# The local head's values kept 16 wide, and one product for each tile of the attention's result

### What is the reference?

```python
h = layer_norm(x, norm1_g, norm1_b)
q, kv = h @ Wq.T, h @ Wkv.T              # 8 heads of 16; k = v = kv
lout = local_attn(q0, k0, v0)            # head 0: softmax over 3 windows of 32 keys, times v0
qs = softmax(q, axis=-1) * 16 ** -0.5    # heads 1 to 7
ks = softmax(k, axis=tokens)
ctx = einsum('bhnd,bhne->bhde', ks, v)
gout = einsum('bhnd,bhde->bhne', qs, ctx)
x = x + concat(lout, gout) @ Wproj.T + bproj
```

### What was edited?

The local head's values stay 16 wide: they are turned back from rows 0 to 15 of the turned query `qcm`, where they stand as keys (job V0). The weights multiply them in 16 products of 16 output rows, which go to four groups of PSUM partitions (job O0), and ScalarE copies the outcome over rows 0 to 15 of `qcm`. The mixed matrix gets the local part of Wproj in its first 16 rows, with `bproj` added to the rows of the second head, whose entries sum to one for each token, so that one product gives a result tile. GpSimd no longer adds the bias to the residual, and scales the weights two tiles at a time with a broadcast factor.

```diff
-        bproj_row = sb("bproj_row", [P, P])
+        bproj_head = sb("bproj_head", [P, P])
...
-        wvwT = sb("wvwT", [P, P], scope=early)
...
+                    sp.wait_ge(S["bordered"], 2)
+                    sp.dma_start(bproj_head[HD:2 * HD, :], bproj.rearrange("(a c) -> a c", a=1).to_broadcast([HD, P])).then_inc(rest_loaded, 16)
...
-                    def values_through_output():
-                        pe.wait_ge(loaded, 16 * N_LOADS)
-                        pe.matmul(wvw_out, rawv[:, :], wprojT[0:HD, :], start=True, stop=True).then_inc(combined, 1)
...
+            pta = sb("pta", [P, BT, P], scope=ph)
+            ptb = sb("ptb", [P, BT, P], scope=ph)
...
-            vw = [sb(f"vw{r}", [P, BT + 1, P], scope=ph) for r in range(3)]
+            v0 = [sb(f"v0{s}", [P, BT + 1, HD], scope=ph) for s in range(2)]
...
-                     (1, "S2"), (1, "S3"), (1, "MIX"), (0, "VW0"), (0, "VW1"), (0, "VW2"), (0, "KT0"), (0, "KT1"), (2, "Y0"), (2, "Y1")]
+                     (1, "S2"), (1, "S3"), (2, "O0"), (1, "V0"), (1, "MIX"), (0, "KT0"), (0, "KT1"), (2, "Y0"), (2, "Y1")]
             JOBS = [[name for part, name in ORDER if part == which] for which in range(3)]
             PART = {name: part for part, name in ORDER}
 
-            BY_ACT = [["HT0", "HT1", "VW0", "VW1", "VW2", "KT0", "KT1"], ["EKT0", "EKT1", "QST0", "QST1"], ["PT0", "PT1", "PT2", "PT3"]]
+            BY_ACT = [["HT0", "HT1", "KT0", "KT1"], ["EKT0", "EKT1", "QST0", "QST1", "V0"], ["PT0", "PT1", "PT2", "PT3", "O0"]]
...
-                    def values(name, c):
-                        for k, j in enumerate(range(c * CT, min((c + 1) * CT, BT + 1))):
-                            ins = pe.matmul(bank(n, name)[:, k * P:(k + 1) * P], hcm[:, j * P:(j + 1) * P], wvwT[:, :],
-                                            start=True, stop=True)
+                    def turn_values(name):
+                        emptied(pe, "QST1", now)
+                        for j in range(BT + 1):
+                            ins = pe.transpose(bank(n, name)[:, j * HD:(j + 1) * HD], qcm[now % 2][0:HD, j * P:(j + 1) * P], ident[0:HD, 0:HD])
+                        return ins
+
+                    def local(name):
+                        emptied(pe, "PT3", old)
+                        emptied(pe, "V0", old)
+                        for t in range(2):
+                            for m in range(BT // 2):
+                                o = bank(n, name)[m * WIN:m * WIN + HD, t * P:(t + 1) * P]
+                                pe.matmul(o, v0[old % 2][:, 2 * m + t, :], pta[:, 2 * m + t, :], start=True, stop=False, skip_group_check=True)
+                            for m in range(BT // 2):
+                                o = bank(n, name)[m * WIN:m * WIN + HD, t * P:(t + 1) * P]
+                                ins = pe.matmul(o, v0[old % 2][:, 2 * m + t + 1, :], ptb[:, 2 * m + t, :], start=False, stop=True,
+                                                skip_group_check=True)
                         return ins
...
-                        emptied(pe, f"PT{2 * c + 1}", old)
-                        emptied(pe, "VW2", old)
+                        emptied(pe, "O0", old)
                         for t in range(CT):
                             j = c * CT + t
-                            o = bank(n, name)[:, t * P:(t + 1) * P]
-                            pe.matmul(o, qcm[old % 2][:, WIN + j * P:WIN + (j + 1) * P], mixs[old % 2][:, :], start=True, stop=False)
-                            pe.matmul(o, pta[:, j, :], vw[old % 3][:, j, :], start=False, stop=False)
-                            ins = pe.matmul(o, ptb[:, j, :], vw[old % 3][:, j + 1, :], start=False, stop=True)
+                            ins = pe.matmul(bank(n, name)[:, t * P:(t + 1) * P], qcm[old % 2][:, WIN + j * P:WIN + (j + 1) * P],
+                                            mixs[old % 2][:, :], start=True, stop=True)
...
+                    job("O0", local)
+                    job("V0", turn_values)
                     job("MIX", mix)
-                    job("VW0", values, 0)
-                    job("VW1", values, 1)
-                    job("VW2", values, 2)
...
-                    def values_out(c):
-                        done(act, f"VW{c}", new)
-                        if new >= 3:
-                            done(act, "Y1", new - 3)
-                        j = min((c + 1) * CT, BT + 1) - c * CT
-                        read(0, act.activation(vw[new % 3][:, c * CT:c * CT + j, :],
-                                               bank(n, f"VW{c}")[:, 0:j * P].rearrange("p (j c) -> p j c", c=P), ACT.Copy))
+                    def values_out():
+                        done(act, "V0", now)
+                        if now >= 2:
+                            done(act, "O0", now - 2)
+                        read(1, act.activation(v0[now % 2][:, :, :], bank(n, "V0")[:, 0:(BT + 1) * HD].rearrange("p (j c) -> p j c", c=HD), ACT.Copy))
+
+                    def local_out():
+                        done(act, "O0", old)
+                        done(act, "V0", old)
+                        for m in range(BT // 2):
+                            ins = act.activation(qcm[old % 2][0:HD, WIN + 2 * m * P:WIN + (2 * m + 2) * P],
+                                                 bank(n, "O0")[m * WIN:m * WIN + HD, 0:2 * P], ACT.Copy)
+                        read(2, ins)
...
-                            done(act, f"Y{m // 2}", old - 1)
+                            done(act, "O0", old - 1)
...
+                    if old is not None:
+                        local_out()
                     if now is not None:
                         weights(2)
                         weights(3)
                     if new is not None:
                         q_exp(2)
                         q_exp(3)
-                        values_out(0)
-                        values_out(1)
-                        values_out(2)
+                    if now is not None:
+                        values_out()
...
-                        ins.then_inc(S["u_raw"], 1)
-                        w(pool, "u_raw", now + 1)
-                        pool.tensor_tensor(u[now % 2][:, :, :], u[now % 2][:, :, :],
-                                           bproj_row[:, :].rearrange("p (a c) -> p a c", a=1).to_broadcast([P, BT, P]),
-                                           ALU.add).then_inc(S["u_ready"], 1)
+                        ins.then_inc(S["u_ready"], 1)
 
                     def normalise(m):
                         w(pool, "s_inv", 4 * now + m + 1)
-                        for j in (2 * m, 2 * m + 1):
-                            ins = pool.tensor_scalar(sm[now % 2][:, j, :], sm[now % 2][:, j, :], linv[:, j:j + 1], None, ALU.mult)
-                        ins.then_inc(S["s_ready"], 1)
+                        mine = sm[now % 2][:, 2 * m:2 * m + 2, :]
+                        pool.tensor_tensor(mine, mine, linv[:, 2 * m:2 * m + 2].rearrange("p (h a) -> p h a", a=1).to_broadcast([P, 2, SPAN]),
+                                           ALU.mult).then_inc(S["s_ready"], 1)
...
+                        w(pool, "u_ready", old + 1)
...
-                    if old is not None:
+                    if old is not None and n < BATCH - 1:
...
+                        if n >= BATCH - 1:
+                            add_down()
...
+                dve.memset(linear_rows[:, :], HD ** -0.5)
+                dve.memset(local_rows[:, :], 0.0)
+                dve.tensor_copy(ctxs[:, 0:HD], ident[:, 0:HD])
...
+                dve.memset(linear_rows[0:HD, :], 0.0)
+                dve.memset(local_rows[0:HD, :], 1.0)
...
-                        link(dve.tensor_scalar(kinv[:, :], kinv[:, :], HD ** -0.5, None, ALU.mult))
+                        link(dve.scalar_tensor_tensor(kinv[:, :], kinv[:, :], linear_rows[:, 0:1], local_rows[:, :], ALU.mult, ALU.add))
...
-                        read(1, dve.tensor_tensor(ctxs[:, :], bank(n, "CTX")[:, 0:P], cst[:, C_HEAD:C_HEAD + P], ALU.mult))
+                        read(1, dve.tensor_tensor(ctxs[:, HD:P], bank(n, "CTX")[:, HD:P], cst[:, C_HEAD + HD:C_HEAD + P], ALU.mult))
...
-                        read(1, dve.tensor_scalar(mixs[now % 2][:, :], bank(n, "MIX")[:, 0:P], kinv[:, 0:1], None, ALU.mult))
+                        read(1, dve.scalar_tensor_tensor(mixs[now % 2][:, :], bank(n, "MIX")[:, 0:P], kinv[:, 0:1], bproj_head[:, :],
+                                                         ALU.mult, ALU.add))
```

More of the change, by code:

```diff
@@ L185, in conv_attn_moe @@
         wqkT = sb("wqkT", [P, 2 * P], scope=early)
-        wvwT = sb("wvwT", [P, P], scope=early)
         wprojT = sb("wprojT", [P, P], scope=early)
         with ExitStack() as ph:
-            rawv = sb("rawv", [HD, P], scope=ph)
             rawu = sb("rawu", [P, CT, P], scope=ph)
@@ L206, in conv_attn_moe @@
             rest_loaded = sem("rest_loaded", ph)
-            combined = sem("combined", ph)
             high = sem("high", ph)
```

(59 more changed lines are left out.)

### What did one profiled run look like?

How to read it: one execution, slowest core, us unless ns; L and a number is a source line. 1 busy time by engine, 2 the same in 40 slices (tenths; PEclk the granted TensorE clock), 3 DMA queues, 4 the chain that set the end, 5 groups by cost and what they waited for, 6 DMA issues and landing times.

```text
span 818.1 us, 19815 instructions
## 1 busy us (share of the span) xinstructions
PE 737.2 (90%) x5201; PEld 627.8 (77%) x5201; DVE 596.5 (73%) x1935; ACT 469.1 (57%) x1254; POOL 469.6 (57%) x525
## 2 busy tenths in 40 slices
PE   2999999378999999976999999999989999999992
PEld 1343333167999999866889898999989999999991
DVE  3698898766899998748677776646535656688885
ACT  4445542157777777545665556676665555666661
POOL 1111211036688999955377775777777764466662
PEclk9999999878999999989999999999999999999996
DMA  7221120120000000000211112433323322356664
GB/s 194 101 73 52 52 76 0 50 88 1 2 2 2 2 2 2 2 0 1 78 55 53 54 53 69 111 83 83 85 77 93 105 78 67 118 151 174 176 186 132
DMA packets 56087, 56.86 MB, mean 70 GB/s; under 512 B 10149, under 2 KB 47669, under 8 KB 55605
## 3 DMA queue, kind: packets, MB, share of 16 engines
q1 hardware_dynamic: 46416, 37.89, 16.6%
q0 software_dynamic: 8448, 17.45, 6.3%
q10 hardware_dynamic: 1124, 0.34, 0.2%
HBM read 32.95 MB, written 22.69 MB: 68 GB/s over the span
## 4 chain that ended last, share of the span: by engine, by line
PE 57%; DVE 12%; ACT 4%; issue 4%; DMA 1%; POOL 1%; DVEq 0%; SPq 0%; POOLq 0%; ACTq 0%
PE bank L1485 10%; PE bank L1457 5%; PE bank L1470 5%; PE bank L1459 5%; PE bank L1458 5%; PE bank L753 3%; PE bank L1795 2%; PE bank L787 2%; PE bank L1442 2%; PE bank L1751 2%; PE bank L816 2%; PE bank L818 2%; PE bank L817 2%; PE bank L794 2%; PE bank L759 1%
## 5 line engine op out<-in xcount | busy, mean ns | idle before, releaser
L1388 POOL DMA_INDIRECT mixed<-yt,sidx x136 | 131.3, 965 | 86.3 <-ACT yt L1543 52.7
L1485 PE MATMUL bank<-w2T,hmt 128*128 (+1 forms) x816 | 114.1, 276 | 0.0
L566 DVE TENSOR_TENSOR res<-bank,norm 128x512 f32<-128x512 f32 x144 | 91.5, 683 | 16.4 <-PE bank L369 13.3
L1485 PEld LDWEIGHTS bank<-w2T,hmt 128*128 128x128 f32 (+1 forms) x816 | 102.3, 192 | 0.1
L1562 DVE TENSOR_TENSOR hm<-bank,sl 128x342 f32<-128x342 f32 x136 | 69.8, 514 | 37.3 <-ACT sl L1510 33.6
L1556 DVE TENSOR_TENSOR xl<-bank,xh 128x128 fp32r<-128x128 f32 x136 | 39.4, 290 | 65.9 <-ACT xh L1505 63.3
L463 POOL TENSOR_TENSOR redu<-redu_full,redu 32x512 fp32r<-32x512 f32 x16 | 20.5, 1284 | 110.8 <-ACT redu L435 110.8
L1239 POOL DMA_INDIRECT xs<-hx,didx x64 | 62.1, 970 | 24.8 <-issue 18.6
L1510 ACT ACTIVATE sl<-bank 128x342 f32<-128x342 f32 x136 | 62.1, 457 | 16.7 <-PE bank L1459 6.1
L369 PEld LDWEIGHTS bank<-redu,w_taps 128*128 128x128 f32 x144 | 26.3, 194 | 57.9 <-DVE res L566 35.9
L369 PE MATMUL bank<-redu,w_taps 128*128 128x512 f32 x144 | 66.3, 508 | 4.4 <-DVE res L566 3.4
(11 more groups left out here) (283 smaller groups left out, 2079.1 us busy)
## 6 DMA issues: line engine op xcount, KB each, us to landing
xg<-xs SPq DMA_DIRECT2D x136, 65.0 KB
res<-mixed SPq DMA_DIRECT2D x14, 512.0 KB, 4.1
xcm<-in_x_by_channel SPq DMA_DIRECT2D x8, 512.0 KB, 5.0
tok<-in_x SPq DMA_DIRECT2D x8, 512.0 KB, 4.2
out<-tok SPq DMA_DIRECT2D x14, 256.0 KB
mixed<-yt,sidx POOLq DMA_INDIRECT x136
w2T<-in_L_ffn_w SPq DMA_DIRECT2D x1, 1536.0 KB, 6.6
raw<-in_L_ffn_w SPq DMA_DIRECT2D x1, 1368.0 KB, 6.1
```

The source lines that it names most:

```text
L566: dve.tensor_tensor(prod[t].rearrange("p (h w) -> p h w", w=SIDE), tapb[g % TB][:, :].rearrange("p (h w) -> p h w", w=SIDE), norm[s][:, 16 ...
L1388: pool.indirect_dma_start(mixed, bass.IndirectOffsetOnAxis(sidx[n % RY][:, :], 0), yt[n % RY][:, :], None).then_inc(scattered[n % RS], 16)
L1485: ins = pe.matmul(y_bank(n)[:, 0:P], hmt[n % 2][0:m, k, :], w2T[0:m, c], start=(k == 0), stop=(k == len(HT) - 1))
```

### How long did it take before?

| | before |
|---|---|
| time, median of 3 runs | 816.09 us (815.07 to 817.29) |
| the profiled execution | 819.88 us, span 818.1 us |
| mean granted TensorE clock | 0.967 |
| PE busy in the span | 737.2 us (90%) |
| DVE busy | 596.5 us (73%) |
| POOL busy | 469.6 us (57%) |
| ACT busy | 469.1 us (57%) |

### What happened to the run time?

Run time went up by 0.98%.

| | before | after |
|---|---|---|
| time, median of 4 runs | 815.58 us (812.96 to 817.29) | 823.01 us (821.08 to 826.12) |
| the profiled execution | 819.88 us, span 818.1 us | 822.85 us, span 821.0 us |
| mean granted TensorE clock | 0.967 | 0.952 |
| PE busy in the span | 737.2 us | 719.9 us |
| POOL busy | 469.6 us | 429.3 us |

The kernel became about 1% slower: the ratio of the mean times is 1.0098, with a 95% interval of 1.0056 to 1.014. PE and POOL are busy for 17 and 40 us less, and the time still grew.

The account below looks back on a forecast made before the run. TensorE bound the 20.65 us step; with it relieved, DVE would limit steps to about 19.5 us: 1.1 us less in seven or eight steps, 8 us, plus 1 to 2 from the last image, giving 806 us, range 797 to 814.

Parts of the forecast that it names:

- That TensorE bound the kernel before, and that it would lose several us a step: Steady attention stage: TensorE busy for all of a 20.65 us step, falling to about 16.7 us.
- The 16 narrow products: TensorE, local head's values: 16 products of 16 columns to four output quarters, overlapping, put at 0.9 us a step.
- the nine turns: TensorE: nine narrow turns added by the change, put at 0.6 us a step.
- The forecast's way to a slower kernel: Narrow products run serially (3.5 us), late copies delay exponentials and DVE; steps 20.9 us or more, 818 us; slower: 0.08.
- That GpSimd would fall to about 14 us a step: GpSimd (POOL), from 18.31 us a step: loses 2.4 us for the bias and about 2 in the scaling.
- That DVE with its 19 us becomes the limit and steps take about 19.5: Steady steps: DVE keeps nearly all its 19.04 us and becomes the limit; steps fall from 20.65 to about 19.5 us.
- the forecast counted 8: Steady attention steps: 1.1 us less in each of seven or eight, 8 us.
- That the four copies lie where ScalarE waits for DVE anyway: ScalarE ahead of the second half's exponentials: four copies, about 0.38 us each, in waits of 6.1 us in two steps.
- That the last image gains 1 to 2 us: Last image: its result waits for all its weights but has a shorter product; gain 1 to 2 us.

### Why was the prediction wrong?

Main cause of the outcome: the change took away the work that had kept TensorE busy without a break, and the steps, no longer bound by TensorE, came to be bound by a loop that the change itself lengthened, on a TensorE that now idles in each step and whose granted clock then falls in some. The loop goes from one image's first scores through DVE, ScalarE and TensorE to the next image's first scores; ScalarE's four copies of the local head's outcome stand in it. Both parts were shown by taking them out. With added products in TensorE's idle time, the clock stayed at 1.00 in the steady steps and the kernel took 818.1 us for the 823.0 of the changed one (815.7 before); with that and the four copies put behind the exponentials, it took 811.3 us. Over the seven steps from the first image's first scores to the last one's, that kernel took 138.24 us for 143.50 before; with the copies where the change has them and the clock kept up it was 144.82, and with the clock falling 148.35, the changed kernel. Moving the copies by itself was worth little (821.8 us), because TensorE then idled while it waited for them and the clock fell in every steady step.

- That TensorE bound the kernel before, and that it would lose several us a step: right. It was busy for all of a 20.65 us step and is now busy for 17.7 at full clock; 16.7 was said. The 16 narrow products were put at 0.9 us and took 0.99 (255.22 to 256.21 us in the trace), the nine turns were put at 0.6 and took 0.66. The forecast's way to a slower kernel, that the narrow products run one after another, did not happen.
- That GpSimd would fall to about 14 us a step: right, 12.5 to 14.6.
- That DVE with its 19 us becomes the limit and steps take about 19.5: this is the step that failed. DVE is busy for 18.5 us, but a step is as long as the loop: first scores, DVE's work to the maximum of the keys, the keys' exponentials on ScalarE, turns and query on TensorE, next scores. A sum of one engine's busy time does not show it. In the changed kernel the loop takes 13.41 us on DVE's side and 7.47 back, 20.88. With the copies moved and TensorE filled it takes 12.34 and 7.63, 19.97: even then a step is longer than DVE's busy time, and the seven steps gain 5.3 us where the forecast counted 8.
- That the four copies lie where ScalarE waits for DVE anyway: wrong. Of the 6.1 us in two steps that the forecast counted, 3.05 a step, only 1.42 lay ahead of the second half's exponentials in the kernel before, for copies of 1.5; and that time lies ahead of the moment at which the narrow products are done. The copies waited 1.39 us for TensorE, began at 256.35 us, when the exponentials' input was ready at 256.34, and held these up for 1.4 us, DVE for 0.71. The second half of the forecast's own slower case, with late copies that delay the exponentials and DVE and steps of 20.9 us, came true without its first half. With the clock kept up, the place of the copies was worth 0.92 us a step (20.89 against 19.97).
- What was not thought of: the granted clock. In the changed kernel TensorE idles 2.97 us in each steady step (the second to the sixth of the seven) before it turns the keys' exponentials. In three of these five the clock then fell: they showed 0.92 in the mean and took 21.7 to 22.0 us for 20.88. With its idle time filled, every steady step took 20.88 or 20.89. Over the seven steps that is 3.5 us with the copies early, and 9.9 with the copies late.
- That the last image gains 1 to 2 us: from its first scores to the first product of the next stage the changed kernel takes 22.97 us for 24.55, which fits in size. The forecast put it on a shorter result product; no run separates that from the shorter waits of DVE in this stretch.

The seven steps and the end of the attention give a loss of about 3.3 us between the two traces, the spans 2.9 and the medians 7.4. The profiled execution of the kernel before was one of its longer ones (819.88 us at a mean granted clock of 0.967). In 16 further runs of it the four shortest, 812.2 to 814.2 us, show a mean clock of 0.971 to 0.973 and the four longest, 817.2 to 819.0, one of 0.965 to 0.967; in which of its parts the clock differs is not shown by a trace.

### What carries over to other kernels?

Before work is taken from an engine that is busy for a whole step, follow one step around: from an operation to the same operation a step later, over all engines and their fixed orders. Where that length is above the next engine's busy time, the step falls to it and no further. An operation put into an engine's order costs nothing only if its input comes early enough for it to end before the operation behind it could start; idle time ahead of its input does not help. And where TensorE will no longer be busy throughout, price its remaining work at the lower clock too, or give the idle time something to do.

### What did the runs show of the hardware?

- The clock fell after TensorE had been idle for 2.97 us in one step and not after the same wait in another: eight turns of 128 columns took 0.87 us after the one (243.72 to 244.59) and 1.71 after the other, at a granted clock of 1.00 and 0.50, its two levels of 2.4 and 1.2 GHz. With the copies moved, after waits of 2.31 us, the result's 16 instructions took 3.0 to 3.75 us in place of 1.99 in all six steps that had this wait (at a granted clock of 0.50 in the longest). With products added in the idle time, and waits of at most 0.43 us left in a steady step, the clock stayed at 1.00. The Trainium skill (TensorE: Matmul & The Clock Gate, What's actually happening) says that "the default state is throttled, and activity releases the throttle"; the traces agree: of the steady steps, all with a mean below 1.00 (0.85 to 0.92) have a wait of 2.31 or 2.97 us, and those with products in its place show 1.00.
- Work that is useless to the result paid: with the copies moved, 1.9 us of added products a step brought the steady steps from between 20.8 and 22.5 us to 19.97.
- The 16 products with weights 16 columns wide, which go to four groups of output partitions, took 0.99 us, 0.062 each, where those with weights of 128 columns take 0.23 (8 in 1.82 us, 258.07 to 259.89). The Trainium skill (TensorEngine Tiling (Array Packing), When to Use Tiling) gives four side by side for narrow weights of 32 columns; the trace agrees: with weights of 16 it shows 3.7 times the pace of full-width ones.
- DVE's eight normalisations of the next image took 2.13 us in place of 3.28, with no change to them. In the kernel before they ran beside GpSimd's work (260.69 to 263.97, GpSimd busy to 263.88), now they start after it (262.37, GpSimd done at 262.10). In the kernels with the copies moved they run beside GpSimd for 0.8 us and take 2.42 or 2.43. So their time goes with the overlap, but no run isolates the cause, and it did not shorten the step: DVE still waits 0.41 us for the next scores behind them.
